# State-space stack: a read of its own for the first two rows of B, the norm's weight and shift on ScalarE, the gate's sigmoid earlier

### Which function is being tuned?

```python
for l in range(4):
    xz = x @ in_w[l];  u, z = split(xz, 2)                 # 256 channels each
    u = silu(cb + sum(pad(u)[:, k:k+L] * cw[:, k] for k in range(4)))
    proj = u @ xpw                                          # dt: 8, B: 16, C: 16
    delta = softplus(dt @ dtw + dtb);  A = -exp(A_log)
    # along the sequence, for 16 states n and 256 channels:
    h = exp(delta * A) * h + (delta * u) * B[n];  y = sum_n h * C[n]
    y = (y + u * D) * silu(z)
    x = (x + y @ ow - mean) * rsqrt(var + 1e-5) * ln_w[l] + ln_b[l]
```

### Which lines change?

The weight and shift of the norm ahead of turns 2 to 7 go from two operations of VectorE to one plain multiply on VectorE and one activation on ScalarE. The first four rows of B are read in two halves, and the first input waits for the first half alone. ScalarE's order changes: `log_z` is ahead of `softplus`, and `sigmoid_z` is ahead of `copy_delta` and of the next turn's first decays.

```diff
--- before.py
+++ after.py
@@ -797,7 +797,8 @@
                                       "mag_exped", "mag_logged", "du_copied", "delta_copied"))
         decayed, rated = marks("decayed", steps), sem("m3_rated")
 
-        scaled, normed = marks("scaled", [n for n in NORMS if n not in (0, 1, *LAST)]), marks("normed", NORMS)
+        shifted, normed = marks("shifted", TURNS[2:]), marks("normed", [n for n in NORMS if n not in TURNS[2:]])
+        scaled = marks("scaled", [*TURNS[2:], *AFTER])
         u_made, sz_made, delta_made, du_made, gated = (marks(k, TURNS) for k in ("u_made", "sz_made", "delta_made", "du_made", "gated"))
         scanned = marks("scanned", steps)
         own_feeds = [(u, q, s) for u in TURNS for q, s in ((0, 0), (0, 1), (1, 0), (2, 0), (3, 0))]
@@ -809,6 +810,7 @@
 
         rows_out = sem("m3_rows_out")
         b_in, c_in = ([sem(f"m3_{k}_in{q}") for q in range(Q)] for k in "bc")
+        first_in = sem("m3_first_in")
         block = ctx.enter_context(nc.Block())
 
         @block.sync
@@ -819,6 +821,10 @@
                     if q:
                         sp.wait_ge(pool_fed.sem, pool_fed.at((u - 1, q)))
                 b = u % 2
+                if q == 0:
+                    sp.dma_start(b_ring[:, 0, 0:2], C.rows[f"m3{u // 2}"][b, 0:2, :].unsqueeze(0).to_broadcast([P, 2, S])).then_inc(first_in, 16)
+                    sp.dma_start(b_ring[:, 0, 2:4], C.rows[f"m3{u // 2}"][b, 2:4, :].unsqueeze(0).to_broadcast([P, 2, S])).then_inc(b_in[0], 16)
+                    return
                 sp.dma_start(b_ring[:, q], C.rows[f"m3{u // 2}"][b, 4 * q:4 * q + 4, :].unsqueeze(0).to_broadcast([P, 4, S]))\
                     .then_inc(b_in[q], 16)
 
@@ -879,7 +885,10 @@
 
             def convolve(u):
                 b, l = u % 2, u // 2
-                pe.wait_ge(normed.sem, normed.at(u))
+                if u in TURNS[:2]:
+                    pe.wait_ge(normed.sem, normed.at(u))
+                else:
+                    pe.wait_ge(shifted.sem, shifted.at(u))
                 pe.wait_ge(tapped.sem, tapped.at(l))
                 for h in range(H):
                     for k in range(K):
@@ -969,6 +978,12 @@
                 act.wait_ge(var_logged.sem, var_logged.at(n))
                 activation(rstd[:, n % 2, :], rstd[:, n % 2, :], ACT.Exp, scale=-0.5).then_inc(rooted.sem, rooted.step(n))
 
+            def shift(n):
+                b, l = n % 2, n // 2 - 1
+                act.wait_ge(scaled.sem, scaled.at(n))
+                activation(z[:, seq(b)], head[:, 0], ACT.Identity, scale=ln[:, 0, l:l + 1], bias=ln[:, 1, l:l + 1])\
+                    .then_inc(shifted.sem, shifted.step(n))
+
             def sigmoid_u(u):
                 act.wait_ge(convolved.sem, convolved.at(u))
                 if u == 0:
@@ -1043,10 +1058,10 @@
             copy_low(0)
             log_z(0)
             softplus(0)
+            sigmoid_z(0)
             copy_delta(0)
             act.wait_ge(prepared.sem, prepared.at("decay"))
             decays(0, 0)
-            sigmoid_z(0)
             skips(0)
             for u in TURNS:
                 more = u + 1 in TURNS
@@ -1055,6 +1070,8 @@
                 decays(u, 2)
                 square(u + 1)
                 root(u + 1)
+                if u + 1 in TURNS[2:]:
+                    shift(u + 1)
                 decays(u, 3)
                 decays(u, 4)
                 if more:
@@ -1068,13 +1085,13 @@
                 decays(u, 6)
                 if more:
                     copy_low(u + 1)
+                    log_z(u + 1)
                     softplus(u + 1)
                 decays(u, 7)
                 if more:
-                    log_z(u + 1)
+                    sigmoid_z(u + 1)
                     copy_delta(u + 1)
                     decays(u + 1, 0)
-                    sigmoid_z(u + 1)
                     skips(u + 1)
             for n in (AFTER[1], LAST[1]):
                 square(n)
@@ -1102,7 +1119,7 @@
                     .then_inc(scanned.sem, scanned.step((u, j)))
 
             def feed(u, q, s):
-                dve.wait_ge(b_in[q], 16 * (u + 1))
+                dve.wait_ge(b_in[q] if (q, s) != (0, 0) else first_in, 16 * (u + 1))
                 if q:
                     dve.wait_ge(du_copied.sem, du_copied.at(u))
                 else:
@@ -1125,16 +1142,15 @@
                 dve.wait_ge(rooted.sem, rooted.at(n))
                 if n < 2 or n in LAST:
                     v.tensor_tensor(z[:, seq(b)], head[:, 0], rstd[:, b, :], ALU.mult).then_inc(normed.sem, normed.step(n))
+                elif n not in AFTER:
+                    v.tensor_tensor(head[:, 0], head[:, 0], rstd[:, b, :], ALU.mult).then_inc(scaled.sem, scaled.step(n))
                 else:
                     l = n // 2 - 1
                     v.scalar_tensor_tensor(head[:, 0], head[:, 0], ln[:, 0, l:l + 1], rstd[:, b, :], ALU.mult, ALU.mult)\
                         .then_inc(scaled.sem, scaled.step(n))
                     dve.wait_ge(scaled.sem, scaled.at(n))
-                    if n in AFTER:
-                        ins = v.scalar_tensor_tensor(x[:, seq(b)], head[:, 0], ln[:, 1, l:l + 1], x[:, seq(b)], ALU.add, ALU.add)
-                    else:
-                        ins = v.tensor_scalar(z[:, seq(b)], head[:, 0], ln[:, 1, l:l + 1], None, ALU.add)
-                    ins.then_inc(normed.sem, normed.step(n))
+                    v.scalar_tensor_tensor(x[:, seq(b)], head[:, 0], ln[:, 1, l:l + 1], x[:, seq(b)], ALU.add, ALU.add)\
+                        .then_inc(normed.sem, normed.step(n))
 
             def make_u(u):
                 dve.wait_ge(u_sig.sem, u_sig.at(u))
```

### What did one profiled run look like?

How to read it: one execution, slowest core, us unless ns; L and a number is a source line. 1 busy time by engine, 2 the same in 40 slices (tenths; PEclk the granted TensorE clock), 3 DMA queues, 4 the chain that set the end, 5 groups by cost and what they waited for, 6 DMA issues and landing times. The chain is left out here.

```text
span 755.2 us, 8600 instructions; the slowest of 8 cores (746.0 to 755.2 us)
## 1 busy us (share of the span) xinstructions
PE 542.8 (72%) x2609; PEld 369.4 (49%) x2609; DVE 536.7 (71%) x847; ACT 393.6 (52%) x999; POOL 369.2 (49%) x217
## 2 busy tenths in 40 slices
PE   4018006798739478985688888898897788889886
PEld 2017004445526137763456666566665433664474
DVE  3898863255573975655889999899899457637653
ACT  4540003446516525324687687687786168538743
POOL 0557000134402550004779889789798557307620
PEclk9999556879976699997699999999998989999999
DMA  3798000000000500001451641642633000000000
GB/s 64 221 307 272 4 1 0 1 1 2 1 1 16 195 0 1 1 0 35 191 189 51 210 155 72 223 125 100 226 101 125 0 0 1 1 1 0 1 1 15
DMA packets 24396, 54.97 MB, mean 73 GB/s; under 512 B 8704, under 2 KB 11550, under 8 KB 23838
## 3 DMA queue, kind: packets, MB, share of 16 engines
q1 hardware_dynamic: 23342, 54.26, 22.3%
q10 hardware_dynamic: 1008, 0.17, 0.1%
HBM read 53.78 MB, written 0.56 MB: 72 GB/s over the span
## 5 line engine op out<-in xcount | busy, mean ns | idle before, releaser
L1237 POOL TENSOR_TENSOR m_hs<-m_hs,m_c_ring 128x1024 f32<-128x1024 f32 x64 | 149.9, 2363 | 11.8 <-DVE m_hs L1101 11.8
L1101 DVE TENSOR_TENSOR_SCAN m_hs<-m_bank,m_inp 128x1024 f32<-128x1024 f32 x64 | 144.4, 2277 | 1.2 <-PE m_bank L917 0.9
L917 PE MATMUL m_bank<-m_hs,w_c_ident 128*128 128x256 f32 x512 | 129.7, 405 | 8.4 <-POOL m_hs L1237 8.3
L917 PEld LDWEIGHTS m_bank<-m_hs,w_c_ident 128*128 128x128 f32 x512 | 99.4, 201 | 37.2 <-POOL m_hs L1237 21.7
L1032 ACT ACTIVATE m_bank<-m_delta,m_decay 128x255 f32<-128x255 f32 x256 | 106.1, 461 | 16.8 <-DVE m_hs L1101 15.9
L1229 POOL TENSOR_TENSOR m_inp<-m_b_ring,m_du 128x1024 f32<-128x1024 f32 x24 | 56.7, 2361 | 31.4 <-ACT m_du L1015 15.8
L1114 DVE TENSOR_TENSOR m_inp<-m_b_ring,m_bank 128x1024 f32<-128x1024 f32 x40 | 47.6, 1207 | 0.9 <-DMA m_b_ring<-m_rows 0.9
L1814 POOL TENSOR_TENSOR a_prob<-a_prob,a_rden 128x512 f32<-128x512 f32 (+1 forms) x16 | 23.5, 1466 | 41.6 <-DVE a_rden L2090 41.6
L2439 PE MATMUL p_gbank<-p_prod,w_c_ident 128*128 128x128 f32 x112 | 14.7, 294 | 38.9 <-POOL p_prod L2408 38.9
L2019 ACT ACTIVATE a_prob<-a_bank,a_nmax 128x128 f32<-128x128 f32 (+1 forms) x64 | 26.1, 419 | 26.7 <-DVE a_nmax L2086 26.7
L2649 ACT ACTIVATE p_ht<-p_tps 32x512 f32<-32x512 f32 x1 | 0.6, 587 | 67.5 <-PE p_tps L2655 67.5
(11 more groups left out here) (427 smaller groups left out, 1358.5 us busy)
## 6 DMA issues: line engine op xcount, KB each, us to landing
m_c_ring<-m_rows SPq DMA_DIRECT2D x36, 512.0 KB, 9.2
m_b_ring<-m_rows SPq DMA_DIRECT2D x35, 512.0 KB, 8.2
w_m_tap_rows<-in_m_tap_rows SPq DMA_DIRECT2D x4, 512.0 KB
w_m_in_w<-in_m_in_w SPq DMA_DIRECT2D x5, 256.0 KB
w_c_pos<-in_c_pos SPq DMA_DIRECT2D x1, 1024.0 KB
w_moe_gate<-in_moe_gate SPq DMA_DIRECT2D x1, 1024.0 KB
w_moe_up<-in_moe_up SPq DMA_DIRECT2D x1, 1024.0 KB
w_moe_down<-in_moe_down SPq DMA_DIRECT2D x1, 1024.0 KB
```

The costliest lines, as they stand in the source:

```text
L917: ins = mm(y_ps[u % 2][:, h], C.ident[:], hs[:, q % 2, h, s, :], start=False, stop=j == STEPS[-1] and s == 3)
L1101: v.tensor_tensor_scan(flat(hs[:, q % 2, h]), flat(dA[h]), flat(inp[:, q % 2, h]), 0.0, ALU.mult, ALU.add)\
L1237: nc.gpsimd.tensor_tensor(hs[:, q % 2, h], hs[:, q % 2, h], c_ring[:, q], ALU.mult)\
```

### How fast was the old version?

| what | value |
|---|---|
| time before | 759.7 us, median of 3 runs (759.08 to 760.37) |
| the profiled execution | 757.07 us |
| its span, slowest of 8 cores | 755.2 us (cores 746.0 to 755.2) |
| busy over the span | TensorE 72%, VectorE 71%, ScalarE 52%, GpSimd 49% |
| scans, L1101 on VectorE | 64 x 2277 ns = 144.4 us, idle before them 1.2 us |
| inputs, L1114 on VectorE | 40 x 1207 ns = 47.6 us, idle before them 0.9 us |
| weighing by C, L1237 on GpSimd | 64 x 2363 ns = 149.9 us |
| decays, L1032 on ScalarE | 256 x 461 ns = 106.1 us, idle 16.8 us |
| reads of B, L822 | median 8.2 us from issue to landing |

### What happened to the run time?

Change in run time: -1.1%.

The changed kernel takes 750.4 us, median of 6 runs, beside 758.7 us for the kernel before in 6 runs: 8.3 us less, a ratio of 0.9893 with a 95% interval of 0.9858 to 0.9928. Medians count every execution, the ratios leave out executions in the chip's slower state, so where a median and a ratio differ a little, the ratio decides.

A forecast was written before the change was run, and what follows sets the result against it. VectorE was taken to bound the state-space stack. The terms, 6.1 + 1 + 3.5 - 2 = 8.6 us, came off 759.7 us to give about 751.2 us, between 748.2 and 754.8 us.

The forecast's parts named there:

- The wait for the sigmoid: VectorE's waits before the gate's factor for ScalarE's last exponential should all but go: 6.1 us over seven turns.
- the logarithm fits into the 1.22 us: On ScalarE, the logarithm moved ahead costs nothing, as it fits into the 1.22 us wait for the dt projection.
- the first turn: Of VectorE's 3.0 us wait before the gate's factor there, 1 us counted as gain, since the input then waits for B.
- The norm: On VectorE, the shift leaves six times and the multiply falls from 492 to about 411 ns: about 3.5 us with hand-over.
- 1.5 us of slack: Convolution's sigmoid ends at 494.65, VectorE uses it at 496.19; ScalarE's shift lengthens the way there by some 0.45 us.
- The split read: The half read of B should land early enough for inputs up to 0.9 us sooner per turn; nothing counted.
- The rival: Split delays B's second half and C's reads, 1.5 us more per turn, about 762 us; slower by over 0.2%: chance 0.03.
- The 2 us for new waits: About 2 us taken off for new waits on B, GpSimd and TensorE, which keep less slack in a shorter turn.
- 7.1 us forecast for the order: Gain from ScalarE's new order at VectorE's wait before the gate's factor: 6.1 us in seven turns, 1 us in the first.

### Why was the prediction right in its total, and where its terms were wrong?

**The total.** It said 751.2 us, within 748.2 to 754.8 us, and faster; the kernel takes 750.4 us, 8.3 us less. (Its terms add up to 751.1 us.) That it comes so close is in part luck: the norm gave some 2.4 us less than forecast, and TensorE's clock, which the prediction did not have, gave back about as much.

**The main cause** is the order of ScalarE's instructions. With the gate's logarithm ahead of softplus and its last exponential ahead of the delta copy and the next decays, and nothing else changed, the kernel took 749.3 us beside 757.1 us, a ratio of 0.9888 (0.9857 to 0.9919); with the whole change it is 0.9893. VectorE does not wait for the gate's sigmoid any more, and an undisturbed turn of the stack fell from 28.49 to 27.59 us. With useless work put on VectorE at just that place, so that the gate's factor `sz` came 0.78 us later, the turn was 28.38 us and most or all of the gain was gone (756.2 beside 756.1 us, ratio 0.9983, 0.9961 to 1.0004).

**The wait for the sigmoid: right, sized at 6.1 us for seven turns.** With the new order alone, six turns gained 6 x 0.90 = 5.4 us without any help of the clock. The argument that the logarithm fits into the 1.22 us for which ScalarE waits for the dt projection held: that wait is 0.60 us in the changed kernel, and VectorE's waits did not grow in an undisturbed turn of the new order alone. For the first turn 1 us was counted, because B would then be waited for; that was low: VectorE stood there 0 to 2.4 us for B in the changed kernel, and on its slowest core the stretch up to the second `sz` fell by 1.9 us against that of the kernel before.

**The norm: wrong, 3.5 us forecast, about 1.1 us measured.** The step that failed: "1.5 us of slack" between the end of the convolution's sigmoid and its use on VectorE was taken as the slack of the whole chain. VectorE does save 0.59 us ahead of the turn's third scan. But the convolution starts behind ScalarE's shift, 10.3 us after `sz` as before, so the sigmoid ends 0.6 us later against VectorE's order. From there ScalarE works through decays, the exponential of z, the copy of B and C, softplus and the last decays; its one long wait, 1.22 us for the dt projection, hangs on that copy of its own and so passes the delay on. With the shift moved alone, the last decays started 23.4 us after `sz`, as before. The turn's last scan then waits for those decays, and starts 0.98 instead of 0.60 us behind the start of the operation ahead of it; the other 0.20 us came back as a longer wait for the gate's sigmoid. The turn stayed at 28.49 us and the kernel took 760.0 beside 757.1 us (why it was slower is open); on top of the new order the shift brings an undisturbed turn from 27.59 to 27.40 us, 1.1 us in six turns, which the times of the kernels do not resolve. The slack that counts is the smallest one down the chain, not that at its first use. The Trainium skill, "Perfetto Trace Analysis", section "Optimizing Scalar/DVE Operations", says that with VectorE saturated, offloading some work to ScalarE may make sense; here VectorE was busy for 27.57 of 28.50 us, and the hand-over gave 0 to 0.19 us of the 0.59, since ScalarE's results are what VectorE needs next.

**The split read: right to count nothing for it.** Without it the changed kernel took 748.9 beside 757.1 us, ratio 0.9879 (0.9852 to 0.9906). The half read lands some 0.9 us sooner on a quiet core (3.0 to 3.5 instead of 3.9 to 4.4 us after its issue), but the first input starts 6.25 us after the issue. The same page of the Trainium skill, "Perfetto Trace Analysis", says in its section "DMA Optimizations" that splitting DMAs into smaller chunks may allow some to start sooner; the earlier landing of the first half agrees on quiet cores, and in an undisturbed turn nothing waited for it. The rival, that the split delays the reads behind it and costs 1.5 us in each turn, came true in small: behind the first turn GpSimd waited for B on four cores of the changed kernel, 0.9 to 5.2 us in all, and on none without the split or before. The times do not show it.

**The 2 us for new waits: right in kind.** VectorE waited 5.1 us for B on the slowest core, 1.5 us of them in the first turn and 2.5 us in the fifth; on four of the 8 cores it did not wait for B at all behind the first turn. The write of that turn's rows, 1.5 us for other turns from its issue to that of the first read, took 4.6 us. Such a late write was there before as well (4.1 us on the slowest core) and cost 0.93 us, since more of it lay behind the 0.8 us wait for the sigmoid.

**What was not in the prediction: TensorE's clock.** Before, six of the 8 cores had two or three turns of 29.6 to 30.3 us among turns 2 to 7, most of them every second one, with the clock granted at 0.50 (1.2 GHz) for 3.4 us, some 8 us behind `sz`. TensorE had idled for 1.30 us ahead of it, waiting for the gate. With the new order alone that idle time is 0.39 us, and the drops in turns 2 to 7, 16 before, are 2 there and 2 in the changed kernel, each behind a wait for B: 2.79 us of idle time in the changed kernel's turn of 30.82 us. A useless product put into the 1.30 us, with nothing else changed, removed every drop from turns 2 to 7 and made the kernel faster, 754.2 beside 756.1 us, ratio 0.9963 (0.9943 to 0.9983). So, as an estimate from that kernel, 2 to 3 us of the 8.3 come by the clock: 2.0 us by its medians, 2.5 us by its six turns in the mean of the cores (173.7 to 171.2 us), and up to 3.5 us on a core that had three drops, as six turns summed to 174.55 us on such a core before and 171.08 us on one without. The Trainium skill, "TensorE: Matmul & The Clock Gate", section "What's actually happening", says that the clock is gated by how busy TensorE has been of late, between 1.2 and 2.4 GHz; the trace agrees, with a granted clock of 0.50 in the drops and 1.00 outside them.

The ledger, then: 7.1 us forecast for the order and 7.8 us measured with its share of the clock; 3.5 us forecast for the norm and about 1.1 us by the turns; nothing for the split and nothing measurable. The order alone, with the split, with the shift and with both took the same time within the intervals (ratios 0.9888, 0.9887, 0.9879 and 0.9893), so the kernels' times single out the order and cannot weigh the rest.

### What carries over to other kernels?

Where one engine bounds a loop and another feeds it, first order the feeder's instructions by when their results are needed; that gave the whole gain here, while taking work off the bound engine gave next to none, because the feeder's chain, which then set the length of the turn, did not get shorter. Before moving an operation, follow its result down to the last place where the bound engine waits on that chain, and take the smallest slack on the way. When turns of one length alternate with longer ones, look at TensorE's granted clock in short stretches: idle time of an engine that does not bound the kernel can be what slows the engine that does.

### What did the runs show of the hardware that was not expected?

- TensorE's clock fell to 0.50 for 3.4 us after an idle stretch of 1.1 to 2.8 us ahead of the output product, and in none of turns 2 to 7 where that stretch was 0.18, 0.39 or 0.43 us. But the same 1.30 us in every turn of cores 2 and 7 before brought no drop at all in turns 2 to 7, and on most other cores in every second one; 2.13 us, behind a wait for B, brought none in the changed kernel on core 4. No drop in turns 2 to 7 came without such a stretch, but when it comes is not settled by it.
- The small write of the rows to HBM took 1.5 us up to the next issue in nearly all turns, but 3.0 to 4.8 us in one and the same turn on four to six of the 8 cores, in the kernel before, in the changed one, with the order alone, and without the split or the shift. No run here shows why. It is what the largest of the waits for B came from.
